# Rows of a routed stage added by the next stage, shared expert in the head, second feed-forward kind routed as well

## What was changed

In ffn0 the tail is gone. The shared expert is computed in the head, tile by tile, between statistics, normalisation and logits (`Entry` with `also`), and the weighted rows are left in DRAM: the stage returns a `Pending` with the row numbers and weights. The next stage gathers and adds them: at the front of its head (`LateSum`, in ffn1 and ssd), in its periods (attn, which now also takes its statistics there and starts one period earlier), or in `put_out` behind the last stage. ffn1 is routed in the way of ffn0, with two rows for each token and 71 slots of one 256x256 expert each, and the bias is added by two products with a row of ones. In the routing, the expert of each slot is found on all partitions and transposed, where it was computed on one partition. The routed experts' weights of ffn0 are all split by GpSimd behind the head; before, the last of them and the shared expert's were split by ScalarE and VectorE behind the routing.

```diff
+class LateSum:
+
+
+    def __init__(self, g, st, x, pending, sem, ring):
+        self.nc, self.x, self.pending, self.ring = g.nc, x, pending, ring
+        self.rows = st.sb("late_rows", [P, ring, pending.k, D])
+        self.landed = [sem(f"late_landed{b}") for b in range(ring)]
+        self.term, self.summed = sem("late_term"), sem("late_summed")
...
+    def gather(self, pool, t):
+        k = self.pending.k
+        at_least(pool, self.summed, t - self.ring + 1)
+        for r in range(k):
+            j = t * k + r
+            self.nc.gpsimd.indirect_dma_start(
+                self.rows[:, t % self.ring, r, :], None, self.pending.rows,
+                bass.IndirectOffsetOnAxis(ap=self.pending.slot_index[:, j:j + 1], axis=0)
+            ).then_inc(self.landed[t % self.ring], 16)
+
+    def add_two(self, dve, t):
+        k = self.pending.k
+        for w in range(2):
+            dve.wait_ge(self.landed[(t + w) % self.ring], 16 * k * ((t + w) // self.ring + 1))
+        for r in range(k):
+            for w in range(2):
+                j = (t + w) * k + r
+                xt = self.x[:, t + w, :]
+                if r:
+                    dve.wait_ge(self.term, t * (k - 1) + 2 * (r - 1) + w + 1)
+                self.nc.vector.scalar_tensor_tensor(
+                    xt, self.rows[:, (t + w) % self.ring, r, :], self.pending.weight_of[:, j:j + 1], xt, ALU.mult, ALU.add
+                ).then_inc(self.summed if r == k - 1 else self.term, 1)
...
+class Entry:
+
+
+
+    LAG, GROUP, RX = 6, 4, 4
...
+    def on_gpsimd(self, pool):
+        nc = self.nc
+        nc.gpsimd.memset(self.minus_half[:], -0.5).then_inc(self.half_set, 1)
+        pool.wait_ge(self.half_set, 1)
+        for t in range(self.tiles + 2):
+            if t < self.tiles and self.late:
+                self.late.gather(pool, t)
+            n = (t - 5) // self.GROUP
+            if t >= 5 and (t - 5) % self.GROUP == 0:
+                now = slice(n * self.GROUP, (n + 1) * self.GROUP)
+                pool.wait_ge(self.mv_done, (n + 1) * self.GROUP)
+                nc.gpsimd.tensor_scalar(self.var_eps[:, now], self.mv[:, now, 1], LN_EPS, None, ALU.add
+                                        ).then_inc(self.eps_done, 1)
+                pool.wait_ge(self.eps_done, n + 1)
+                nc.gpsimd.tensor_tensor(self.rstd[:, now], self.var_eps[:, now], self.minus_half[:, now], ALU.pow
+                                        ).then_inc(self.rstd_done, 1)
...
+    def on_vector(self, dve, also=lambda t: None, extra=0):
+        nc = self.nc
+        for j in range(self.tiles + self.LAG + extra):
+            if j < self.tiles:
+                if self.late:
+                    if j % 2 == 0:
+                        self.late.add_two(dve, j)
+                    dve.wait_ge(self.late.summed, j + 1)
+                nc.vector.bn_stats(self.stats[:, j, :], self.x[:, j, :]).then_inc(self.stats_done, 1)
+            if 1 <= j <= self.tiles:
+                dve.wait_ge(self.stats_done, j)
+                nc.vector.bn_aggr(self.mv[:, j - 1, :], self.stats[:, j - 1, :]).then_inc(self.mv_done, 1)
+            t = j - self.LAG
+            if 0 <= t < self.tiles:
+                self.normalise(dve, t)
+            if t >= 0:
+                also(t)
...
+    def on_tensor(self, pe, also=lambda t: None, extra=1, free=lambda t: None):
+        nc, g = self.nc, self.g
...
+        pe.wait_ge(self.narrow_loaded, 16)
+        for t in range(self.tiles + extra):
+            if t < self.tiles:
+                pe.wait_ge(self.xn_done, t + 1)
+                at_least(pe, self.copied, t - 1)
+                free(t)
+                for k in range(KC):
+                    mm = nc.tensor.transpose(self.xT_ps[t % 2][:, k * P:(k + 1) * P], self.xn[:, t % self.RX, k * P:(k + 1) * P],
+                                             g.ident[:])
+                mm.then_inc(self.xT_done, 1)
+            if 1 <= t <= self.tiles:
+                u = t - 1
+                pe.wait_ge(self.copied, u + 1)
+                for k in range(KC):
+                    mm = nc.tensor.matmul(self.logits_ps[:, u * self.width:(u + 1) * self.width],
+                                          self.xT[:, u % 2, k * P:(k + 1) * P], self.narrow[:, k, :], start=(k == 0),
+                                          stop=(k == KC - 1))
+                mm.then_inc(self.logits_done, 1)
+            also(t)
...
+        for c in range(columns):
+            mm = nc.tensor.transpose(expert_ps[0:1, c * P:(c + 1) * P], expert_f[:, c:c + 1], g.ident[:])
+        mm.then_inc(experts_put, 1)
...
+        for c in range(columns):
+            op = nc.vector.tensor_scalar(ended[:, c, :], end_of[:], token[:, c:c + 1], None, ALU.is_le)
+        chain(dve, op)
+        chain(dve, nc.vector.tensor_reduce(expert_f[:], ended[:], AX_X, ALU.add))
+        nc.vector.tensor_scalar(expert_f[:], expert_f[:], E - 1.0, None, ALU.min).then_inc(ends_done, 1)
...
-        ends = spare[0:1, 0:slots * E].rearrange("p (i e) -> p i e", e=E)
-        chain(dve, nc.vector.tensor_tensor(ends, iota[0:1, :].unsqueeze(2).broadcast_to([1, slots, E]),
-                                           end_of[0:1, :].unsqueeze(1).broadcast_to([1, slots, E]), ALU.is_ge))
-        chain(dve, nc.vector.tensor_reduce(expert_f[:], ends, AX_X, ALU.add))
-        chain(dve, nc.vector.tensor_scalar(expert_f[:], expert_f[:], E - 1.0, None, ALU.min))
-        nc.vector.tensor_copy(expert_index[:], expert_f[:]).then_inc(routed, 1)
+        dve.wait_ge(experts_put, 1)
+        nc.vector.tensor_copy(expert_index[:], expert_ps[0:1, 0:columns * P]).then_inc(routed, 1)
         dve.wait_ge(hot_used, T)
         nc.vector.tensor_copy(row_index[:], table_ps[:, 0:slots]).then_inc(rows_ready, 1)
...
-            for b in range(YS):
-                pool.wait_ge(ys_stored[b], 16 * len(range(b, slots, YS)))
-            for t in range(tiles):
-                at_least(pool, added, t - YG + 1)
-                for r in range(TOP):
-                    j = t * TOP + r
-                    nc.gpsimd.indirect_dma_start(yg[:, t % YG, r, :], None, ys_rows,
-                                                 bass.IndirectOffsetOnAxis(ap=slot_index[:, j:j + 1], axis=0)
-                                                 ).then_inc(yg_landed[t % YG], 16)
...
+            def shared(t):
+                if t < tiles:
+                    at_least(act, s_gu, t - 1)
+                    nc.scalar.copy(sxT_hi[:, t % 2, :], xT_ps[t % 2][:, 0:D]).then_inc(s_xhi, 1)
+                u = t - 2
+                if 0 <= u < tiles:
+                    act.wait_ge(s_gu, u + 1)
+                    at_least(act, s_h, u - 1)
+                    nc.scalar.activation(ssilu[:, u % 2, :], gu_ps[u % 2][:, 0:D], ACT.Silu).then_inc(s_silu, 1)
+                u = t - 3
+                if 0 <= u < tiles:
+                    act.wait_ge(s_hT, u + 1)
+                    at_least(act, s_down, u - 1)
+                    nc.scalar.copy(shT_hi[:, u % 2, :], hT_ps[:, 0:D]).then_inc(s_hhi, 1)
...
+            def shared(t):
+                if t == 0:
+                    dve.wait_ge(sw_hi, 1)
+                    split_low(nc.vector, 0).then_inc(sw_lo, 1)
+                u = t - 1
+                if 0 <= u < tiles:
+                    dve.wait_ge(s_xhi, u + 1)
+                    at_least(dve, s_gu, u - 1)
+                    nc.vector.tensor_tensor(sxT_lo[:, u % 2, :], xT_ps[u % 2][:, 0:D], sxT_hi[:, u % 2, :].bitcast(F32),
+                                            ALU.subtract).then_inc(s_xlo, 1)
+                u = t - 3
+                if 0 <= u < tiles:
+                    dve.wait_ge(s_silu, u + 1)
+                    at_least(dve, s_hT, u - 1)
+                    nc.vector.tensor_tensor(shid[:, u % 2, :], gu_ps[u % 2][:, D:2 * D], ssilu[:, u % 2, :],
+                                            ALU.mult).then_inc(s_h, 1)
+                u = t - 4
+                if 0 <= u < tiles:
+                    dve.wait_ge(s_hhi, u + 1)
+                    at_least(dve, s_down, u - 1)
+                    nc.vector.tensor_tensor(shT_lo[:, u % 2, :], hT_ps[:, 0:D], shT_hi[:, u % 2, :].bitcast(F32),
+                                            ALU.subtract).then_inc(s_hlo, 1)
+                u = t - 5
+                if 0 <= u < tiles:
+                    dve.wait_ge(s_down, u + 1)
+                    nc.vector.scalar_tensor_tensor(x[:, u, :], out_ps[u % 2][:, 0:D], 0.5, x[:, u, :], ALU.mult,
+                                                   ALU.add).then_inc(s_took, 1)
...
+            entry.on_vector(dve, shared, 5)
...
             mask_vector(dve, score)
+            dve.wait_ge(s_took, tiles)
             dve.sem_inc(mask_ready, 1)
...
-            for u in range(LATE, NU):
-                dve.wait_ge(w_hi_late, u - LATE + 1)
-                split_low(nc.vector, u).then_inc(w_lo_late, 1)
...
+            rt_vector(dve)
+            rt_vector_late(dve, score)
...
```

(220 more changed lines are left out.)

784 lines of the change are left out of this document (308 added, 476 removed).

## The computation

```python
# first kind: 16 experts of hidden width 128, 4 for each token, and a shared expert of width 256
scores = sigmoid(x @ gate_w.T)
topk_w, topk_idx = top_k(scores, 4)
combine = zeros((T, 16)).at[arange(T)[:, None], topk_idx].add(topk_w / (topk_w.sum(-1, keepdims=True) + 1e-20))
g = silu(einsum('th,ehi->tei', x, expert_gate))
u = einsum('th,ehi->tei', x, expert_up)
y = einsum('te,teh->th', combine, einsum('tei,eih->teh', g * u, expert_down))
return y + (silu(x @ shared_gate) * (x @ shared_up)) @ shared_down

# second kind: softmax over 8 true and 2 null experts, the 2 best of them; what falls on null experts
# is dropped, and the rest is scaled to sum to 1
y = sum over e of combine[:, e] * (x @ expert_w[e] + expert_b[e])
```

## The kernel as it stood

| what | value |
|---|---|
| time, median of 3 runs | 3652.38 us (3640.59 to 3653.1) |
| the profiled execution's own time | 3657.81 us |
| its span in the trace | 3656.0 us |
| PE, PEld, DVE, ACT, POOL busy | 74%, 62%, 60%, 31%, 33% |

### One profiled run, no edit

One profiled execution on the slowest core, in us unless ns is written; L12 is line 12 of the kernel. 1 busy time (PEld: TensorE's weight loads), 2 busy tenths in 40 slices (PEclk: granted clock), 3 DMA queues, 4 the chain that ended last, 5 costly groups with the idle time before them and its releaser, 6 DMA issues. The chain is left out here.

```text
span 3656.0 us, 99230 instructions
## 1 busy us (share of the span) xinstructions
PE 2701.1 (74%) x36860; PEld 2248.7 (62%) x36860; DVE 2185.7 (60%) x5246; ACT 1122.1 (31%) x2839; POOL 1224.5 (33%) x1319
## 2 busy tenths in 40 slices
PE   4578876367777777765478876599778887886898
PEld 4467766356666666664367766477656666665676
DVE  5845567366565656635845567477556565664576
ACT  1444432233343333311444432100133333332100
POOL 3044457432322323303044457200044444442100
PEclk9999998589899989975899988599767787876799
DMA  5034433100000000003034433100000000000001
GB/s 164 9 117 130 129 104 105 33 3 4 4 4 4 4 4 4 4 4 118 9 120 130 131 102 106 36 0 0 25 1 1 0 0 0 0 0 24 0 0 46
DMA packets 120243, 153.51 MB, mean 42 GB/s; under 512 B 19786, under 2 KB 102106, under 8 KB 119874
## 3 DMA queue, kind: packets, MB, share of 16 engines
q1 hardware_dynamic: 93858, 77.07, 6.8%
q0 software_dynamic: 26016, 71.08, 6.7%
HBM read 98.01 MB, written 50.07 MB: 41 GB/s over the span
## 5 line engine op out<-in xcount | busy, mean ns | idle before, releaser
L498 POOL DMA_INDIRECT s_ffn_xg<-xn_rows,s_ffn_row_index x286 | 270.9, 947 | 493.1 <-PE s_ffn_xT_ps L713 293.6
L963 DVE SCALAR_TENSOR_TENSOR x<-s_ffn_y_ps,s_ffn_combine,x 128x256 f32 (+1 forms) x512 | 247.8, 484 | 110.5 <-PE s_ffn_y_ps L1004 74.6
L609 DVE TENSOR_TENSOR s_ffn_exT_lo<-s_ffn_xT_ps,s_ffn_exT_hi 128x256 fp32r<-128x256 f32 x286 | 121.5, 425 | 280.4 <-ACT s_ffn_exT_hi L529 280.4
L507 POOL DMA_INDIRECT s_ffn_ring<-ys_rows,s_ffn_slot_index x256 | 244.1, 953 | 110.3 <-issue 77.1
L2168 DVE STREAM_TRANSPOSE s_attn_S<-s_attn_o 128x128 f32<-128x128 f32 x256 | 79.9, 312 | 320.8 <-PE s_attn_o L2342 320.4
L2342 PE MATMUL s_attn_o<-s_attn_MQ,s_attn_S 32*32 32x40 f32 x8192 | 148.7, 210 | 103.4 <-issue 76.5
L1004 PE MATMUL s_ffn_y_ps<-s_ffn_w_hi,s_ffn_xT_hi 128*128 128x512 f32 x512 | 216.9, 424 | 1.4 <-DVE s_ffn_xT_lo L944 1.4
L1004 PE MATMUL s_ffn_y_ps<-s_ffn_w_lo,s_ffn_xT_hi 128*128 128x512 f32 x512 | 203.9, 398 | 0.0
L1004 PE MATMUL s_ffn_y_ps<-s_ffn_w_hi,s_ffn_xT_lo 128*128 128x512 f32 x512 | 203.9, 398 | 0.0
L529 ACT CAST s_ffn_exT_hi<-s_ffn_xT_ps 128x256 fp32r<-128x256 f32 x286 | 106.7, 373 | 297.4 <-PE s_ffn_xT_ps L713 296.8
L2342 PEld LDWEIGHTS s_attn_o<-s_attn_MQ,s_attn_S 32*32 32x32 f32 x8192 | 123.3, 116 | 114.9 <-issue 112.9
(11 more groups left out here) (387 smaller groups left out, 8539.7 us busy)
## 6 DMA issues: line engine op xcount, KB each, us to landing
ys_rows<-s_ffn_ys SPq DMA_DIRECT2D x286, 128.0 KB, 2.0
xn_rows<-s_ffn_ring SPq DMA_DIRECT2D x32, 256.0 KB, 2.1
s_ffn_xg<-xn_rows,s_ffn_row_index POOLq DMA_INDIRECT x286, 2.8
x<-in_L_attn_x_dram SPq DMA_DIRECT2D x4, 1024.0 KB, 9.6
s_ffn_staged<-n_L_ffn_expert_gate_dram SPq DMA_DIRECT2D x16, 256.0 KB, 5.8
s_ffn_staged<-in_L_ffn_expert_up_dram SPq DMA_DIRECT2D x16, 256.0 KB, 5.9
s_ffn_staged<-n_L_ffn_expert_down_dram SPq DMA_DIRECT2D x8, 512.0 KB, 6.3
s_ffn_ring<-ys_rows,s_ffn_slot_index POOLq DMA_INDIRECT x256, 2.8
```

The source lines that it names most:

```text
L498: nc.gpsimd.indirect_dma_start(xg[:, i % XG, :], None, xn_rows, bass.IndirectOffsetOnAxis(ap=row_index[:, i:i + 1], axis=0)).then_inc(xg_l ...
L507: nc.gpsimd.indirect_dma_start(yg[:, t % YG, r, :], None, ys_rows, bass.IndirectOffsetOnAxis(ap=slot_index[:, j:j + 1], axis=0)).then_inc( ...
L609: nc.vector.tensor_tensor(lo[:, j % 2, :], xT_ps[j % 2][:, 0:D], hi[:, j % 2, :].bitcast(F32), ALU.subtract).then_inc(xlo, 1)
L963: nc.vector.scalar_tensor_tensor(xt, y_ps[u][:, j * D:(j + 1) * D], combine[:, bass.ds(t, 1), e], xt, ALU.mult, ALU.add).then_inc(weighed, 1)
```

## Measured

Change in run time: +3.7%.

The changed kernel takes 3780.59 us (median of four runs, 3778.07 to 3791.29), the kernel before 3649.93 us beside it: slower by 3.7%, ratio 1.037, 95% interval [1.034, 1.040]. I had forecast 3550 us.

A forecast was written before the change was run, and what follows sets the result against it. It took GpSimd's gathers to bound the first kind's tails and TensorE the second kind. The terms, from -336 for the tails to +80 behind the last stage, sum to -117; with 15 us allowed for starts and drains: 3550 us, range 3465 to 3650.

The forecast's parts named there:

- the two stages at 60 us shorter each: Second-kind stages: single-expert slots replace 219 us of dense products, -105 each, the route adds 45; -120 together.
- a slot of the second kind at 1.6 us: Second-kind stages: 71 single-expert slots in each, estimated at 1.6 us a slot, replace 219 us of dense products, -105.
- Late rows in the fourth stage: Head of the fourth stage: the third stage's gathers, 160 us, replace a head of 62 us; +114.
- State-space stage: Head of the state-space stage: it becomes bound by 64 gathers (80 us); +25.
- Attention: Attention stage: takes the first stage's 128 gathers; waits absorb most of 4.7 us of new additions a period; +20.
- The first kind: First-kind stages: both tails go, -336; shared expert in the two heads, +130; routing, -30.
- The tails: End of each first-kind stage: 128 gathers 1.25 us apart, 168 us a tail; both go, -336.
- The shared expert: Moves into the two first-kind heads at an estimated 3.5 us a tile, +130 together.
- The route: First kind's routing loses the table of ends on one partition and the late weight splits; -30.
- The output: Behind the last stage: the last 64 gathers stand alone; +80.
- The way to the other side: Shared head 5 us a tile, second-kind slot 2.2 us, attention periods 4 us longer: about 3740 us; slower: 0.17.

## Review

### Why the prediction was wrong

**The main cause of the measured outcome.** Routing the second feed-forward kind costs 211 us: with its dense products put back, and all else as changed, the kernel took 3569 us instead of 3781, and beat the kernel before by 2.4%. The dense form needed no gathers of results at all; the routed one saves products, but pays in three places. Its two stages are no shorter than before (319 and 321 us against 299 each, without late rows in them); its results cost 92 us in the head of the state-space stage (826.6 us, and 735.0 with the rows left out) and 74 us behind the last stage, where 64 gathers 1.25 us apart stand alone. I had put the two stages at 60 us shorter each. In the traces the parts are 27 and 32 us for the two stages against the dense products in the same changed kernel, 92 and 74 for the rows.

**The step that failed most: a slot of the second kind at 1.6 us.** A slot of one 256 x 256 expert took 2.72 us, in both stages, which over 142 slots is 159 us more than forecast. The clock is most of it. TensorE came into the slots at a granted clock of 0.50 and kept it for the 190 us of the slots. With 48 dense products put before them, and the slots unchanged, the clock rose to 1.00 within a burst of 13.6 us, stayed there for all but the last few slots, and a slot took 1.8 us; the kernel took 3692 us, 88 less.

The head in front is not what sets the two kernels apart: the dense products of the kernel before began at 0.50 as well, at 2379 us, and ran at 1.00 from 2382.5 us, and the slots of the first kind came from 0.50 at 230.5 us to 1.00 at 235.5 us. The slots of the second kind never did: not in the fourth stage, where the head before them kept TensorE busy for 9 us of 50, and not in the sixth, where it was 35 us of 50. So the estimate of 1.6 us, which stood without its working and near the 1.8 us of a slot at the full clock, took for granted that routed slots raise the clock as dense products do. What in these slots keeps it down no run here separates.

The Trainium skill says in "TensorE: Matmul & The Clock Gate", Part 1, that "the default state is throttled, and activity releases the throttle". For the dense products, the burst and the first kind's slots the trace agrees; the second kind's slots, with TensorE's records filling 50 us of 50, stayed at 0.50 for 190 us, and there the measurement decides. The rest, 1.8 against 1.6 us, was not tried apart; the pair of bias products takes some 0.4 us of the 1.8.

**Late rows in the fourth stage (results of the third stage, which the fourth gathers and adds): +176 us, forecast +114.** Taking the third stage's rows out of that stage made it 175.5 us shorter. (The forecast's own figures, 160 us of gathers in place of a head of 62 us, give +98; it names nothing for the other 16.) The gathers' own pace was nearly right, 168 us of work and issue gaps for 128 where I had 160; what I missed is that they take turns in one queue with the inverse deviations, and each group of those waits for statistics of tiles whose rows are still on the way: 46.3 us in eight waits. With the deviations moved four tiles back the waits fell to 5.4 us, and the two stages with such heads became 62 us shorter together, the kernel about 50 us faster. "GPSIMD Engine Reference" in the Trainium skill calls GpSimd, under "Key points", the only engine for gathers; in the trace of the changed kernel all of them, 384 of results and 428 of normalised rows, stand in its queue.

**State-space stage: +83 us, forecast +25.** With the second kind's rows left out this stage took 735 us, so the rows cost it 92 us and the new head gains 9. Of the 92, 36.5 us are waits for statistics and 9.5 us waits for the additions to free the buffers of the gathered rows. My step, that the head is bound by 64 gathers at 80 us, counted the gathers' pace and not the turns: they spanned 131 us.

**Attention: +60 us, forecast +20.** That the additions mostly fit between the scan steps was right: they are 83 us of work on VectorE, and the periods became 27 us longer. But without the late rows the stage took 49 us less: these 27 us, and 22 us because the first scan step waits for the first rows. The other 11 us are 15 us more over the periods, into which the statistics moved, and 4 us less at the front. I had counted the additions in the steady state, and neither the front nor the statistics.

**The first kind: -301 us for two stages, forecast -236.** The tails were sized rightly (168 us each) and did go. The shared expert makes the head longer by 44 us a stage, where I had 65 (3.5 us a tile, the figure behind it, gives 112 us for a head of 56 to 69 and so about 50; the tiles came 3.0 us apart). The slots themselves became faster, which I hadn't foreseen: from the first gather to the end of the stage's products about 276 us instead of 300. What TensorE waited for within the slots, before (from 200 to 480 us):

```profile
PE s_ffn_out_ps L718 <- DVE s_ffn_ehT_lo L622: 53.7, 136, 0.6
```

Before 136 of the products with the down weights it stood 0.4 us for the low part of the hidden rows, which VectorE forms (a value goes into the products as a rounded high part and the low part that is left). After (from 240 to 490 us) no such wait is left. In the new loop the transpose of the hidden rows stands right behind the products with the gate and up weights, and not last in its slot; that this order is the cause is read from the code and the trace, and wasn't tried. The route fell by 6 us a stage, not by 15.

**The output: +74 us net of the old store, forecast +80.** Right: a line of gathers with nothing to hide it.

**The way to the other side** that I had named, with a slot at 2.2 us, attention periods 4 us longer and a shared head at 5 us a tile, was put at about 3740 us. Its own terms add up to some 3775. That this lies so near the 3781 measured is luck: the shared head was cheaper than forecast, the slot dearer than even there, and the heads with late rows, which cost 62 and 58 us more than forecast, were not in it.

In all, the first kind's change saves 301 us and pays 235 us (60 in attention, 176 in the fourth stage) for rows that are only moved; what is left, some 65 us and the faster heads (87 us between the traces with the dense products put back), the second kind's routing turns into a loss.

### What to carry to other kernels

Work that a slow queue does (here a gather each 1.25 us) costs nothing only where that queue has room beside something longer: in attention 128 gathers cost 49 us, in a head of 62 us they cost 176, and behind the last stage all of their time. Where gathers and small dependent operations share a queue, place each operation behind the gathers whose landing it doesn't wait for. And when dense products are replaced by fewer ones in short slots, ask at which clock the engine comes to them and whether they raise it as the dense ones did, and price the slot at both: here 2.72 us at the half clock and 1.8 us at the full one.

### What the runs showed of the hardware that I had not expected

Slots 2.72 us apart kept the half clock for 190 us on end, in two stages, though TensorE's records fill 50 of 50 us; the very same slots kept the full clock once a dense burst had raised it, at 45.4 us busy of 50, but for the last two or three of one stage. So either level held under the same work for over 120 us. The slots of the first kind, also at 0.50 when they began, went up to 1.00 by themselves. A product of 256 columns started 0.21 us after the one before at the half clock and 0.12 us at the full one. A whole slot fell to 1.8 us, not to 1.36; by an estimate from these two times a third of the 2.72 us doesn't change with the clock.
